# Two-layer kernel: three bf16 parts against two float32r halves in the softmax scores, arranged through DRAM or on TensorE

## The chip, the cores and the metric

The kernel runs on the eight cores of one Trainium2 chip, as one launch, and the cores don't exchange anything. The time is that of the slowest core in microseconds; a smaller one is better. A core has TensorE (PE; its weight loads are shown as PEld), VectorE (DVE), ScalarE (ACT), GpSimd (POOL) and SyncE (SP), which only issues transfers here. Each engine runs its own program; semaphores order them.

## The reference

2048 tokens of 128 channels pass two layers. Cut to what matters here:

```python
xn = layernorm(x)
x = x + L0_attn(xn) + L0_ffn(xn)     # softmax attention, 16 heads of 8, causal, over 2048 tokens;
                                     # ternary network 128 -> 512 -> 128 with relu squared
xn = layernorm(x)
x = x + L1_attn(xn) + L1_ffn(xn)     # L1_attn: linear attention, no softmax
# L0_attn: q, k, v = split(xn @ Wqkv + bqkv)
scores = einsum('bthd,bshd->bhts', q, k / sqrt(8)) + triu(-10000, 1)
out = einsum('bhts,bshd->bthd', softmax(scores), v) @ Wout + bout
# L1_ffn: h = x + attention(rmsnorm(x, g1)), again causal softmax, 16 heads of 8, rotated q and k
#         y = h + moe(rmsnorm(h, g2)), 8 experts of 384, the best 2 of each token
```

## The kernel before, in words

**Division.** Every core computes layer 0 for all tokens, since layer 1 needs keys and values of all. Of layer 1 it computes 256 tokens, every eighth.

**Layer 0's attention** ("a0") is 16 jobs: four chunks of 512 queries, in the order 3, 2, 1, 0, times four groups of four heads. A job has two passes over its scores.

- The first takes maxima, in *units*: TensorE multiplies 128 queries by up to 512 keys for two heads at once (L799; one head in rows 0 to 63 of the array, the other in 64 to 127), adds masks on the diagonal (L809), and one reduction of VectorE over both heads takes the maximum (L996). Units have two slots of two PSUM banks each. After the last unit of a job VectorE makes the negated maxima and splits each in two bf16 numbers; a *turn* transposes them (L815), VectorE copies the rows (L1021), and two DMAs of SyncE (L772) put them into rows 48 and 49 of the queries' operand `qs`; the keys' operand `ks` has ones there.
- The second pass is in *groups* of 128 keys: for each of the four heads TensorE computes scores, transposed, with the maximum subtracted by the two extra rows (L857), into one of three banks (`SRING = 3`), ScalarE takes the exponential (L928), GpSimd clears the corner of diagonal groups (L960), and TensorE multiplies by the values (L879, f32) into bank 7. A *move* (L949) by ScalarE ends the job, then `norm`, `flip` and `proj` units finish a chunk. There are 288 maximum units and 160 groups.

The network is woven in: `up` products (L890) into the three banks, relu (L938), a square on GpSimd, `down` products (L896).

**Operands.** An f32 score is made from bf16 parts. ScalarE writes the projected chunk as `flat` and as its bf16 part (L195), VectorE subtracts (L271), ScalarE rounds the rest (L200), VectorE makes the third part (L275). The product of two such numbers is summed over six part pairs, so a head of 8 dimensions has 48 contraction rows. SyncE writes the parts to DRAM, each as often as it is needed (L94), and reads them back with head, dimension and part along the partitions (L102). `PROJECTED` lists eight such operands, query or key by chunk; five come ahead of the attention, and three are split by VectorE between maximum units 7, 14 and 21 (`split_late`, L343). Layer 1 does the same with five key or query operands.

```python
Q_RUNS = ((0, False, 3), (1, False, 2), (2, False, 1))   # the queries' parts h h h m m l
K_RUNS = ((0, True, 3), (0, True, 2), (0, True, 1))      # the keys' parts    h m l h m h
```

**Layer 1's attention** ("a1") is four jobs of four heads for 256 own queries (48 maximum units, 64 groups); group t of 16 needs queries from 16t on. The scores of two heads share a bank, side by side, and one exponential (`HB = 2`), so there are 128 exponentials of 2 x 256 down to 2 x 16 columns.

**What sets the order.** The order of all events is worked out while the program is built: `Plan.merge` keeps one state with an assumed clock for each engine and takes the next event by rules (a special unit first, then by how much work VectorE and ScalarE have left). Each engine issues its instructions in that order, and waits by semaphore: TensorE for `unit_used` (a slot is free), `exped` (a bank is free, or probabilities are there), `max_loaded` (a job's maxima have landed).

## Time and profile before

| | us |
|---|---|
| median of 3 runs | 689.06 (685.66 to 689.79) |
| the profiled execution, its own time | 687.06 |
| its span, slowest core (core 6) | 685.2 |
| spans of the eight cores | 672.0 to 685.2 |
| TensorE busy, matmuls | 596.9 (87%) |
| TensorE busy, weight loads | 260.6 (38%) |
| VectorE busy | 506.6 (74%) |
| ScalarE busy | 403.0 (59%) |
| GpSimd busy | 122.3 (18%) |

The span runs from a core's first to its last instruction; the time of an execution has 1.9 us around it. Busy time of an engine is the sum in which at least one of its instructions ran. Matmuls overlap, so that a TensorE shown busy needn't be at its peak. "Granted clock" is the share of TensorE's full 2.4 GHz; 0.50 is 1.2 GHz. In rows of the trace, L996 is line 996 of the kernel before; `48*128 48x512` is a weight of 48 rows by 128 columns and a moving operand of 48 rows by 512 columns.

### The profile page before, as it was taken

The numbers are of one execution on the slowest core, as the hardware profiler recorded it, in microseconds if no ns is written. First come the engines' busy times: TensorE is split into PE (matmuls) and PEld (weight loads), VectorE is DVE, ScalarE is ACT, GpSimd is POOL, SyncE is SP. The second block draws the span as 40 slices with busy tenths as digits, with TensorE's granted clock in tenths as the row PEclk, the third lists the DMA queues.
The fourth block names the chain that finished last, engine by engine and source line by source line (L and its number), as shares of the span: only waits on it lengthen the run. The fifth ranks groups of instructions, "written<-read, shape, count | busy, mean of one in ns | idle before, by whom it ended". The sixth has DMA issues, their size and how long they took to land. (4 is left out here: it accounts for less than half of the span.)

```text
span 685.2 us, 12665 instructions; the slowest of 8 cores (672.0 to 685.2 us)
## 1 busy us (share of the span) xinstructions
PE 596.9 (87%) x4978; PEld 260.6 (38%) x4978; DVE 506.6 (74%) x780; ACT 403.0 (59%) x911; POOL 122.3 (18%) x167
## 2 busy tenths in 40 slices
PE   4679889999999999999999999989775249999698
PEld 1424432323222333232333344424644004456497
DVE  5778799899999988988888888551485267991254
ACT  3512158788877877888887787554135004665342
POOL 3764220101010011010011112243553000000000
PEclk9968799999999999999999999956998556999699
DMA  5995700000000000000000000000559950000000
GB/s 134 263 238 119 148 1 1 2 1 1 1 2 1 1 1 2 1 2 2 2 1 1 2 3 2 2 1 0 174 115 226 273 128 2 2 4 2 1 1 9
DMA packets 35540, 32.11 MB, mean 47 GB/s; under 512 B 7156, under 2 KB 33924, under 8 KB 35220
## 3 DMA queue, kind: packets, MB, share of 16 engines
q1 hardware_dynamic: 31560, 26.05, 15.8%
q10 hardware_dynamic: 3920, 5.24, 2.6%
q8 instruction: 40, 0.66, 0.4%
q14 instruction: 20, 0.16, 0.1%
HBM read 21.17 MB, written 9.96 MB: 45 GB/s over the span
## 5 line engine op out<-in xcount | busy, mean ns | idle before, releaser
L996 DVE TENSOR_REDUCE a_part_max<-psum 128x2 f32<-128x1024 f32 (+3 forms) x336 | 379.2, 1170 | 60.7 <-PE psum L809 36.6
L928 ACT ACTIVATE a_probs<-psum 128x512 f32<-128x512 f32 (+8 forms) x768 | 335.1, 521 | 137.2 <-PE psum L857 73.9
L879 PE MATMUL psum<-a_probs,values 128*9 128x512 f32 (+15 forms) x1792 | 180.9, 479 | 2.1 <-POOL a_probs L960 1.7
L857 PE MATMUL psum<-qs,ks 50*128 50x512 bf16 (+3 forms) x640 | 166.6, 362 | 6.4 <-ACT a_probs L928 3.8
L799 PE MATMUL psum<-ks,qs 48*128 48x512 bf16 (+3 forms) x640 | 135.8, 359 | 10.6 <-DVE a_part_max L996 6.4
L857 PEld LDWEIGHTS psum<-qs,ks 50*128 50x128 bf16 x640 | 45.8, 94 | 159.3 <-ACT a_probs L928 139.3
L960 POOL TENSOR_SCALAR_AFFINE_SELECT a_probs<-a_probs 128x512 f32<-128x512 f32 x64 | 40.8, 638 | 330.1 <-ACT a_probs L928 329.7
L799 PEld LDWEIGHTS psum<-ks,qs 48*128 48x128 bf16 x640 | 35.6, 94 | 52.7 <-DVE a_part_max L996 32.4
L879 PEld LDWEIGHTS psum<-a_probs,values 128*9 128x9 f32 x1792 | 27.4, 89 | 56.6 <-issue 40.5
L799 PE MATMUL psum<-ks,qs_own 48*128 48x512 bf16 x96 | 24.2, 472 | 27.8 <-issue 15.6
L809 PE MATMUL psum<-future,rows 64*128 64x128 bf16 (+2 forms) x384 | 36.2, 218 | 0.0
L1025 DVE RECIPROCAL a_rden<-psum 128x16 f32<-128x16 f32 (+1 forms) x20 | 4.9, 247 | 37.2 <-PE psum L820 37.1
L809 PEld LDWEIGHTS psum<-future,rows 64*128 64x128 bf16 x384 | 25.6, 96 | 8.3 <-issue 0.5
L938 ACT ACTIVATE hidden<-psum 128x512 f32<-128x512 f32 x16 | 9.6, 597 | 29.6 <-PE psum L890 29.6
L857 PE MATMUL psum<-qs_own,ks 50*128 50x256 bf16 (+15 forms) x256 | 25.7, 235 | 0.0
L820 PEld LDWEIGHTS psum<-ident,a_ctx_rows 128*128 128x128 f32 x144 | 19.7, 210 | 12.4 <-DVE a_part_max L996 8.0
L820 PE MATMUL psum<-ident,a_ctx_rows 128*128 128x36 f32 x144 | 21.7, 298 | 1.4 <-ACT a_ctx_rows L949 1.1
L890 PE MATMUL psum<-cols,fcT 128*128 128x512 f32 x32 | 22.6, 796 | 0.0
L943 ACT COPY a_down_out<-psum 128x128 f32<-128x128 f32 x16 | 4.2, 265 | 30.1 <-PE psum L896 30.1
L896 PE MATMUL psum<-projT,hidden 128*128 128x128 f32 x128 | 21.0, 319 | 1.0 <-DVE x L1049 0.8
L1622 ACT ACTIVATE moe_silu<-psum 128x256 f32<-128x256 f32 x24 | 9.0, 383 | 20.1 <-PE psum L1603 14.3
L1627 POOL TENSOR_SCALAR n_var<-n_var 128x2 f32<-128x2 f32 x1 | 0.2, 219 | 115.0 <-DVE n_var L1672 115.0
(206 smaller groups left out, 561.9 us busy)
## 6 DMA issues: line engine op xcount, KB each, us to landing
ks<-parts SPq DMA_DIRECT2D x16, 384.0 KB, 8.1
parts<-a_probs SPq DMA_DIRECT2D x8, 384.0 KB, 3.1
qs<-parts SPq DMA_DIRECT2D x8, 384.0 KB, 6.1
parts<-a_probs SPq DMA_DIRECT2D x8, 256.0 KB, 3.6
gates<-in_tables SPq DMA_DIRECT2D x1, 2048.0 KB, 9.7
parts<-parts SPq DMA_DIRECT2D x4, 384.0 KB, 5.5
gates<-in_wg ACTq DMA_DIRECT2D x1, 1536.0 KB, 12.5
ups<-in_wu ACTq DMA_DIRECT2D x1, 1536.0 KB, 18.5
```

The lines of the kernel that those rows point to most:

```text
L799: ins = pe.matmul(ps[:, bank + half, m * w:(m + 1) * w], qs[rows(half, False), cq, 2 * j + pr, i * P:(i + 1) * P], ks[rows(half, False), 2 ...
L809: ins = pe.matmul(ps[:, bank + half, 0:len(prs) * w].rearrange("p (m w) -> p m w", w=w)[:, :, masked + after:], c["rows64"][these, part], ...
L820: ins = pe.matmul(ps[:, bank, i * HR:(i + 1) * HR], ctx_rows[:, n % 2, i * P:(i + 1) * P], heads_of_rows, start=True, stop=True)
L857: ins = pe.matmul(bank[:, m, skip:W], ks[rows(half, True), 2 * j + pr, t * P:(t + 1) * P], qs[rows(half, True), cq, 2 * j + pr, skip:W], s ...
L879: ins = pe.matmul(ps[32 * g:32 * g + D + 1, O0, skip:W], values[:, t, HQ * j + g, :], probs[:, k % RING, g % 2, g // 2, skip:W], start=(t ...
L890: ins = pe.matmul(ps[:, bank_of(b), :], fcT[:, what * P:(what + 1) * P], cols[:, n * CH:(n + 1) * CH], start=True, stop=True)
L896: ins = pe.matmul(ps[:, bank_of(b), 0:P], relu[:, g, what * P:(what + 1) * P], projT[:, g, :], start=(g == 0), stop=(g == G - 1))
L928: act.activation(probs[:, k % RING, half, prs[0]:prs[-1] + 1, skip:W], ps[:, bank_of(b), :].rearrange("p (h q) -> p h q", h=HB)[:, :, skip:W],
L938: act.activation(relu[:, g, :], ps[:, bank_of(e), :], ACT.Relu).then_inc(exped, 1)
L960: pool.affine_select(out=corner, in_=corner, compare_op=ALU.is_ge, fill=0.0, base=0, pattern=[[0, 2], [0, 2], [1, masked]], channel_multip ...
L996: dve.tensor_reduce(part_max[live, b, :, kc].rearrange("p (h m i) -> p h m i", h=2, m=2)[:, :, prs[0]:prs[-1] + 1, i], ps[live, bank:bank ...
L1622: act.activation(silu[:, u % G, :], ps[:, u % G, 0:OWN], ACT.Silu).then_inc(silued, 1)
```

## The change

**Operands.** Each projected chunk is kept as two numbers, `high` (f32 rounded to the type float32r, by ScalarE, L301) and `low` (the rest, also float32r, by VectorE, L305). Three products are summed: high by high, high by low, low by high. A head then has 24 contraction rows, and two rows for the maxima make 26, which fit in a band of 32. Four heads stand side by side in the four bands.

**Arrangement.** Nothing goes to DRAM. `placed` multiplies, for each of four bands of an operand, a constant 0/1 matrix by `high` and another by `low` (two float32r matmuls of 512 columns, 32 rows); ScalarE copies the sum into `qs` or `ks`. The maxima go through a `turn` that is now an entry of the three banks: a unit matrix copies the operand, four small products add the maxima in their two rows, and ScalarE writes the operand back.

**Layer 1.** One head has a bank and an exponential, so there are 256 exponentials of 256 down to 16 columns. Diagonal masks come in four parts of 32 rows instead of two of 64.

**Order.** The columns, projections, placements and values of layer 0 become events of the plan. `Plan.best` keeps the 48 best states of a search with the same kind of assumed clock, instead of one. A product may be cut into two column pieces. The first unit of each head pair on a diagonal holds tiles of 256 and 128 keys of one pair, with two reductions. The copies of values, of `m1` and of the columns are ScalarE's; the bias of the values is folded through one product into the output bias.

The diff, cut to its core:

```diff
-Q_RUNS = ((0, False, 3), (1, False, 2), (2, False, 1))
-K_RUNS = ((0, True, 3), (0, True, 2), (0, True, 1))
+GROUPS, BAND = 4, P // 4
+PRODUCT_ROWS, SHIFT_ROWS = 3 * D, 2
+PLACED_ROWS = {Q_HIGH: (0, 1), Q_LOW: (2,), K_HIGH: (0, 2), K_LOW: (1,)}
...
+def placed(pe, target, place, high, low, y, band):
+
+    rows = slice(BAND * band, BAND * (band + 1))
+    pe.matmul(target, place[rows, 2 * y, :], high[rows], start=True, stop=False)
+    return pe.matmul(target, place[rows, 2 * y + 1, :], low[rows], start=False, stop=True)
...
+    def project_high(act, bank, u):
+        act.activation(high[:, u % HELD, :], ps[:, bank, :], ACT.Identity, bias=bias_of(u)).then_inc(high_made, 1)
+
+    def project_low(dve, bank, u):
+        dve.wait_ge(high_made, u + 1)
+        return dve.scalar_tensor_tensor(out=low[:, u % HELD, :], in0=ps[:, bank, :], scalar=bias_of(u), in1=high[:, u % HELD, :],
+                                        op0=ALU.add, op1=ALU.subtract)
...
-                    for half in range(2):
-                        row = 64 * half + SCORE_ROWS
-                        sp.dma_start(qs[row:row + SHIFT_ROWS, cq, 2 * j:2 * j + 2, :].rearrange("o b q -> o (b q)"),
-                                     max_rows[half * R:(half + 1) * R, n % 2, :]).then_inc(max_loaded[n % 2], 16)
...
-                for m, pr in enumerate(prs):
-                    ins = pe.matmul(bank[:, m, skip:W], ks[rows(half, True), 2 * j + pr, t * P:(t + 1) * P],
-                                    qs[rows(half, True), cq, 2 * j + pr, skip:W],
-                                    start=(m == 0), stop=not (masked and late_rows), skip_group_check=True)
...
+                band = rows(s, PRODUCT_ROWS + SHIFT_ROWS)
+                ins = pe.matmul(ps[:, bank_of(b), skip:W], ks[band, j, t * P:(t + 1) * P], qs[band, cq, j, skip:W],
+                                start=True, stop=not (masked and late_keys), skip_group_check=True)
...
+                if kind == "turn":
+                    cq, j = jobs[n]
+                    pe.wait_ge(neg_ready, n + 1)
+                    pe.matmul(ps[:, bank_of(b), 0:W], identr[:], qs[:, cq, j, :], start=True, stop=False, skip_group_check=True)
+                    for i in range(TQ):
+                        ins = pe.matmul(ps[:, bank_of(b), i * P:(i + 1) * P], max_parts[:, n % 2, i, :], identr[:],
+                                        start=False, stop=True, skip_group_check=True)
...
-                    act.activation(probs[:, k % RING, half, prs[0]:prs[-1] + 1, skip:W],
-                                   ps[:, bank_of(b), :].rearrange("p (h q) -> p h q", h=HB)[:, :, skip:W],
-                                   ACT.Exp).then_inc(exped, 1)
...
+                    if what == "turn":
+                        cq, j = jobs[n]
+                        act.copy(qs[:, cq, j, :], ps[:, bank_of(e), 0:W]).then_inc(exped, 1)
...
+    def best(self, begin, width, patience, spread, late):
+        beam, done = [self.first_state(begin)], None
+        while beam:
...
+            beam = [state for _, state in sorted(ahead.values(), key=lambda pair: pair[0])[:width]]
+        return done
```

**The order at three places.** First, TensorE in the front of layer 0. L362 and L295 are the projections, L369 the values (its columns are now an event further on), L354 and L247 transposes, L799/L809 and L810/L822 maxima with masks. Before:

```order
L354 MATMUL psum<-ident,xn 128x128 x4
L362 MATMUL psum<-cols,wqkv 128x512
L354 MATMUL psum<-ident,xn 128x128 x4
L369 MATMUL psum<-wqkv,cols 128x128 x4
L362 MATMUL psum<-cols,wqkv 128x512
L369 MATMUL psum<-wqkv,cols 128x128 x4
L362 MATMUL psum<-cols,wqkv 128x512
L369 MATMUL psum<-wqkv,cols 128x128 x4
L389 MATMUL psum<-v,fbT 16x128
L369 MATMUL psum<-wqkv,cols 128x128 x4
L362 MATMUL psum<-cols,wqkv 128x512 x3
L799 MATMUL psum<-ks,qs 128x128 x4
```

and then the first maximum. Of the change, from the program's start:

```order
L247 MATMUL psum<-ident,xn 128x128 x4
L295 MATMUL psum<-cols,wqkv 128x512
L295 MATMUL psum<-cols,p_wk 128x512
L88 MATMUL psum<-p_high,place 128x512
L89 MATMUL psum<-p_low,place 128x512
L88 MATMUL psum<-p_high,place 128x512
L89 MATMUL psum<-p_low,place 128x512
L247 MATMUL psum<-ident,xn 128x128 x4
L810 MATMUL psum<-ks,qs 128x256 x2
L810 MATMUL psum<-ks,qs 128x128 x2
L822 MATMUL psum<-future,rows 128x256 x2
L822 MATMUL psum<-future,rows 128x2x96 x2
```

The first maxima now stand behind two projections and the placements of one band each, where they stood behind five of eight projections (all eight on TensorE's own list) and the values. On SyncE there stood, of the change there is nothing:

```order
L159 DMA wo<-in_Wout 128x128
L162 DMA ks<-in_ones 2x16384 x2
L94 DMA parts<-a_probs 128x3x512
L94 DMA parts<-a_probs 128x2x512
L94 DMA parts<-a_probs 128x512
L94 DMA parts<-a_probs 128x3x512
L94 DMA parts<-a_probs 128x2x512
```

and so on for eight operands; L102 waits for the L94 of its operand.

Second, ScalarE where layer 1's attention begins (L928 and L957 are the exponentials, the DMAs load experts). Before:

```order
L1780 DMA ups<-in_wu 128x8x384
L1781 DMA downs<-in_wd 128x24x128
L928 ACTIVATE a_probs<-psum 128x512 x2
L928 ACTIVATE a_probs<-psum 128x2x240 x2
L928 ACTIVATE a_probs<-psum 128x2x224 x2
L928 ACTIVATE a_probs<-psum 128x2x208 x2
```

Of the change:

```order
L1828 DMA ups<-in_wu 128x8x384
L1829 DMA downs<-in_wd 128x24x128
L969 CAST qs_own<-psum 128x256
L957 ACTIVATE a_probs<-psum 128x256 x4
L957 ACTIVATE a_probs<-psum 128x240 x4
L957 ACTIVATE a_probs<-psum 128x224 x4
```

The cast is the turn of the first job, a DMA of SyncE before; two exponentials over two heads each have become four over one.

Third, TensorE at the end of layer 0 (L857 and L870 scores, L879 and L893 products, L890 up and L896/L909 down, L820/L831 norm, L825/L836 flip, L842/L854 proj). Before:

```order
L857 MATMUL psum<-qs,ks 128x128 x4
L890 MATMUL psum<-cols,fcT 128x512
L879 MATMUL psum<-a_probs,values 9x256 x4
L879 MATMUL psum<-a_probs,values 9x128 x4
L890 MATMUL psum<-cols,fcT 128x512
L820 MATMUL psum<-ident,a_ctx_rows 128x36 x4
L890 MATMUL psum<-cols,fcT 128x512
L825 MATMUL psum<-ident,a_ctx_tok 128x128 x4
L890 MATMUL psum<-cols,fcT 128x512
L842 MATMUL psum<-wo,a_ctx_cols 128x128 x4
L896 MATMUL psum<-projT,hidden 128x128 x16
```

Of the change:

```order
L870 MATMUL psum<-qs,ks 128x384 x3
L893 MATMUL psum<-a_probs,values 9x512 x4
L870 MATMUL psum<-qs,ks 128x256 x4
L870 MATMUL psum<-qs,ks 128x128 x4
L893 MATMUL psum<-a_probs,values 9x384 x4
L893 MATMUL psum<-a_probs,values 9x256 x4
L893 MATMUL psum<-a_probs,values 9x128 x4
L909 MATMUL psum<-projT,hidden 128x128 x4
L831 MATMUL psum<-ident,a_ctx_rows 128x36 x4
L909 MATMUL psum<-projT,hidden 128x128 x4
L836 MATMUL psum<-ident,a_ctx_tok 128x128 x4
L854 MATMUL psum<-wo,a_ctx_cols 128x128 x4
```

The four up products have moved ahead of this place, and the sixteen down matmuls stand in four runs of four among the last scores, products, norm and flip, instead of behind the proj. Behind the last maximum of layer 0 there stood 60 scores, 5 moves, 4 up and 5 down, and there stand 53, 4, 2 and 4.

## Rows read from the trace of the kernel before

**Rows 1.** The slowest core: us from first to last instruction, mean granted clock.
```profile
core 6: 685.2 us, clock 0.900
```

**Rows 2.** Busy us of each engine (count) by stretch; last: granted clock, DMA share, GB/s.
```profile
0.00:88.50 88.50, 64.22 (x260) 31.65 (x260) 64.43 (x112) 25.14 (x47) 46.31 (x56) 0.83 0.74 174
88.50:431.00 342.50, 332.55 (x2807) 110.44 (x2803) 306.97 (x345) 274.90 (x596) 33.73 (x54) 0.99 0.01 2
431.00:485.00 54.00, 49.02 (x317) 20.67 (x309) 18.16 (x84) 27.31 (x73) 19.55 (x30) 0.72 0.01 1
485.00:543.30 58.30, 32.57 (x162) 24.68 (x164) 32.23 (x88) 17.60 (x34) 21.08 (x26) 0.82 0.77 204
543.30:569.90 26.60, 13.96 (x64) 2.61 (x61) 18.88 (x21) 0.00 (x0) 0.00 (x0) 0.50 0.56 143
569.90:641.00 71.10, 68.66 (x1183) 38.34 (x1181) 45.44 (x65) 44.38 (x132) 0.00 (x0) 0.93 0.01 2
```

**Rows 3.** Groups of the whole run: busy us, mean ns | idle before, releasers.
```profile
L996 DVE TENSOR_REDUCE a_part_max<-psum 128x2 f32<-128x1024 f32 x256 | 301.4, 1221 | 27.1 <-PE psum L799 21.1 <-PE psum L809 3.7
...
L799 PEld LDWEIGHTS psum<-ks,qs 48*128 48x128 bf16 x640 | 35.6, 94 | 52.7 <-DVE a_part_max L996 32.4 <-issue 13.2 <-DVE fcT L1036 1.5
...
L820 PEld LDWEIGHTS psum<-ident,a_ctx_rows 128*128 128x128 f32 x144 | 19.7, 210 | 12.4 <-DVE a_part_max L996 8.0 <-issue 4.3
```

**Rows 4.** VectorE's timeline at its first maxima: start us, us, row, [idle before <-releaser].
```profile
35.76 5.91 DVE L996 TENSOR_REDUCE a_part_max<-psum 128x4 f32<-128x512 f32 x6 [3.90 <-PE psum L809]
```

**Rows 5.** TensorE's timeline: an up product, and a late stretch of layer 1.
```profile
63.54 1.12 PE L890 MATMUL psum<-cols,fcT 128*128 128x512 f32 x2
...
602.15 0.23 PE L857 MATMUL psum<-qs_own,ks 50*128 50x48 bf16 x4
...
602.27 0.39 PE L799 MATMUL psum<-ks,qs_own 48*128 48x512 bf16 x2
602.48 0.39 PE L809 MATMUL psum<-late_columns,rows 64*128 64x512 bf16 x2
602.80 0.35 PE L879 MATMUL psum<-a_probs,values 128*9 128x96 f32 x8
603.09 0.23 PE L857 MATMUL psum<-qs_own,ks 50*128 50x32 bf16 x4
```

**Rows 6.** Groups of 0 to 88.5 us, ScalarE, then VectorE.
```profile
L195 ACT ACTIVATE p_flat<-psum,bias 128x512 f32<-128x512 f32 x4 | 2.8, 688 | 4.7 <-PE psum L362 4.6
...
L271 DVE TENSOR_TENSOR p_rest<-p_flat,a_probs 128x512 f32<-128x512 f32 x8 | 6.8, 845 | 3.2 <-ACT a_probs L195 3.2
L275 DVE TENSOR_TENSOR a_probs<-p_rest,a_probs 128x512 bf16<-128x512 f32 x8 | 5.8, 728 | 0.4
...
L300 DVE TENSOR_TENSOR values<-psum,bias_v 128x512 f32<-128x512 f32 x4 | 2.7, 683 | 0.3 <-PE psum L369 0.3
...
L1036 DVE SCALAR_TENSOR_TENSOR fcT<-psum,gate,fcT 128x512 f32<-128x512 f32 x1 | 0.8, 751 | 0.0
```

**Rows 7.** The stretch 100 to 150 us, columns as in rows 2.
```profile
100.00:150.00 50.00, 48.74 (x374) 13.66 (x369) 47.70 (x47) 41.45 (x86) 2.58 (x4) 1.00 0.01 1
```

**Rows 8.** Group of the maxima's row copies, 88.5 to 431 us.
```profile
L1021 DVE COPY a_max_rows<-psum 32x128 bf16<-32x128 bf16 x15 | 3.1, 207 | 1.9 <-PE psum L815 1.7
```

**Rows 9.** TensorE's timeline behind the last maxima of layer 0.
```profile
434.30 1.05 PE L820 MATMUL psum<-ident,a_ctx_rows 128*128 128x36 f32 x8 [0.29 <-ACT a_ctx_rows L949]
435.29 1.05 PE L879 MATMUL psum<-a_probs,values 128*9 128x512 f32 x8
...
455.07 1.89 PE L879 MATMUL psum<-a_probs,values 128*9 128x512 f32 x8
```

**Rows 10.** VectorE's timeline at the first maxima of layer 1.
```profile
543.33 9.42 DVE L996 TENSOR_REDUCE a_part_max<-psum 64x2 f32<-64x1024 f32 x8 [14.35 <-PE psum L809]
```

**Rows 11.** Groups of ScalarE, 569.9 to 641 us.
```profile
L928 ACT ACTIVATE a_probs<-psum 128x256 f32<-128x256 f32 x8 | 2.7, 381 | 0.6 <-PE psum L863 0.6
...
L928 ACT ACTIVATE a_probs<-psum 128x32 f32<-128x32 f32 x8 | 1.2, 196 | 1.4 <-PE psum L863 1.2
```

More of the change, by code:

```diff
@@ new lines, in __init__ @@
+        self.pieces = []
+        for k, (_, (t, skip, masked)) in enumerate(self.groups):
+            cuts = [skip, width] if width - skip < 2 * piece else [skip, skip + piece, width]
+            self.pieces += [(k, low, high) for low, high in zip(cuts, cuts[1:])]
+        self.whole_group = {k: m + 1 for m, (k, _, high) in enumerate(self.pieces)}
+        self.maxima = [(n, unit) for n, (cq, j) in enumerate(self.jobs) for unit in units_of[cq]]
+        self.last_max_of = {n: f for f, (n, _) in enumerate(self.maxima)}
```

1312 lines of the change are left out of this document (672 added, 640 removed).

## The prediction

> **What bounds the kernel now.** I first read the cores: the slowest core ran 685.2 us [rows 1], and the execution took 687.06, 0.3% under the 689.06 median of the runs. Then busy time by stretch [rows 2], with borders taken from the timelines. It shows five regimes. A, 0 to 88.5: VectorE is busy 64 of 88.5 us and the DMA engines 74%: operands are made, written to DRAM, read back. B, 88.5 to 431: VectorE 307 of 342.5 us (90%), ScalarE 275 (80%), TensorE recorded 97% but with overlapping matmuls. VectorE is the nearest bound, ScalarE is close behind. C, 431 to 485: maxima are finished; the last jobs run as a chain TensorE, ScalarE, GpSimd, TensorE. D and E, 485 to 569.9: layer 1's operands, then its first maxima. F, to 641: exponentials of layer 1. G: experts, untouched.
>
> The bound of B is the row of reductions of 1024 scores, 256 at 1221 ns [rows 3] (32 of them in F), with the narrower ones beside them. Every score needs one reduction element and one exponential before as after; so B can shrink only by idle time.
>
> **A (88.5 to 75).** Gone: the DRAM round trip. VectorE's first maximum stands at 35.76, after 3.90 us idle: its own preparation was finished at 31.9 [rows 4]. In its place come 32 placements (two matmuls each) on TensorE and 32 copies on ScalarE. TensorE before job 0's maxima are done: by the new order, 28 whole-array f32 steps (4 column sets, 8 projections, 4 values, 6 up, 4 down, 2 weight turns) at about 1.1 us [rows 5]: 31 us. 64 placement streams of 512 columns: their price isn't in the trace; two bf16 streams in one row group start 0.21 us apart [rows 5], so about 0.22 each, 14 us. 31 maxima of two streams side by side, at 0.25 with their masks: 8 us. Sum 53 us. At the clock granted in A now, 0.83 [rows 2], 64; it starts at 9 to 10 when the first columns exist: 74 to 75. VectorE's own work is less: 64.4, minus eight splits (6.8 + 5.8), minus values 2.7 [rows 6], plus eight `low` parts at 0.75 (as L1036, [rows 6]): 55, and three casts fall away too. ScalarE: some 54 operations of 512 columns at 0.6 to 0.7, as one of this size and kind now has 0.69 [rows 6]: 34. So TensorE sets it: **-13**. Bounds: full clock, 62; half clock throughout (as in E, [rows 2]), 9 + 106 = 115. I take what this stretch has now, since the new work there is as dense as the old.
>
> **B (342.5 to 340).** VectorE: of the 307, 15 row copies of maxima go (3.1, [rows 8]); the first unit of each head pair is now two reductions, a 512 and a 256 element one, where one unit held both pairs: 1.9 us per job becomes about 2.2, +4.5. 308 us. ScalarE: 275 + 15 turns at 0.6 (they took a DMA before) + the up and down copies moved from C = about 290; the placements fell in A. At today's 90% it is 342; the best stretch now, 100 to 150, holds 95%, 47.70 of 50 [rows 7], which would be 325. ScalarE has 83% there: 349. Both must be kept fed from three score banks and two maximum slots. The searched order and the missing DMA wait help; the price of single-pass f32 loads hurts. I take 340: **-2.5**, between 325 and 362 (ScalarE at its present 80%).
>
> **C (54 to 44).** After the last maximum now stand 60 exponentials, 5 moves, 4 up, 5 down. In the new order: 53, 4, 2, 4. Five job ends in 54 us are 11 us each, of which ScalarE works half [rows 2]; 7 scores and one move fewer is 3 us, two f32 up products, 1.12 each at full clock [rows 5] and near twice that where half the clock is granted, 4 us, and scores fetched ahead of the products (runs of ten) some 3. **-10**, between 0 and -16.
>
> **D (58.3 to 44).** VectorE ends its layer-1 preparation at 529.0 and then waits 14.35 us for the first score matmul, which waits for staged operands [rows 10]. The new preparation takes off VectorE five rest subtractions and five last ones (0.69 and up) and adds five low parts, so it ends no later; ScalarE gets 20 placements at 0.4 to 0.6 (11 us), and in 58.3 us it works only 17.6 [rows 2]. The first maximum follows directly: **-14**, between -8 and -20.
>
> **E (26.6 to 17.5).** The wait for staged keys goes, and the 3 us or so of the DMA that carries the first maxima back. 13 reductions at 1.2, 0.6 for the maxima's parts, 1.0 turn, 0.4 copy: 17.5. A turn is five f32 loads and 768 columns, bounded by 0.5 and 1.6. **-9**, to -5 if masks in 32-row groups (three streams instead of two, at half clock) outlast the reduction.
>
> **F (71.1 to 86).** This is the edit that costs. Two heads now share an exponential of up to 512 columns, 128 in all, and ScalarE is busy 44.4 us [rows 2]; the change makes it 256, one head each, 256 to 16 columns. By busy over count, 256 columns cost 0.34 us and 32 cost 0.15 [rows 11]: 0.24 x 256 = 62 us, +18 on ScalarE. On TensorE, a late group with a maximum takes 0.94 us: 0.12 four scores and masks, 0.53 the maximum, 0.29 products [rows 5]; it is the pace now, while 26 of the 71 us of ScalarE are free. The scores' bf16 loads (94 ns, [rows 3]) become four-byte ones. The nearest row, f32 loads of 128 columns, has 210 ns [rows 3], and eight passes with 36 columns take 1.05 us [rows 9] at full clock, 0.13 each, nearly all load. If they don't overlap, four scores cost up to 0.5 instead of 0.1: +25 over 64 groups, the masked maxima +3. If they do, nothing. Every score also occupies a whole bank out of three. I take **+15**, between 0 and +40: half of the load price, and the smaller exponentials filling idle time.
>
> The Trainium skill ("TensorE: Matmul & The Clock Gate", section "Weight-path perf modes — Fast Weight Load (FWL) and DoubleRow") says that fast weight load needs 128 weights and a type other than FP32. It speaks against this change, and our two load rows agree in direction, 94 against 210 ns. Taken fully, F would be the upper bound and the total 25 us more than the forecast.
>
> **Sum:** -13 - 2.5 - 10 - 14 - 9 + 15 = -33.5; 687.06 - 33.5 = 653.6. Against the median (0.3% higher) **655 us**.
>
> **The rivals.**
> 1. *f32r streams like f32* (slower). f32 takes 1.1 us for 512 columns where bf16 takes 0.22 [rows 5]. B's 128 score quads and about 122 double pairs at 1.05, and 128 products at 1.05 [rows 9] with the narrow ones and norms (25), need 420 us of TensorE, 80 over VectorE; with A and F some 120: 775. It decides from about 0.7 us per 512. Against it: the types are treated apart. Chance 0.04.
> 2. *Four-byte weight loads set the pace* (slower). One load after another at 0.13 to 0.21 us: F +40 instead of +15, and B's 576 scores and as many maximum loads take 75 to 100 us more TensorE time, of which TensorE's recorded 97% leaves perhaps 75 hidden: +25. Total 655 + 50 = 705. It decides where a load costs over 0.1 us more than now and doesn't overlap. This is the skill's rule as a mechanism here. For: 210 against 94 ns. Against: other row groups may load side by side. 0.10.
> 3. *The clock falls.* B is granted 0.99 of 2.4 GHz, C 0.72 as a mean of both levels, E 0.50, which is 1.2 GHz [rows 2]: the grant is low where TensorE waited between bursts. If four-way scores leave such gaps in B, a product takes 1.89 instead of 1.05 [rows 9]; B +35: 690. For: less work per stretch. Against: F had 0.93 with small matmuls. 0.07.
> 4. *The search buys nothing*, ScalarE stays at 80% and becomes the bound: B 362: 677. 0.12.
> 5. *All ends well*: B at 95%, 325, and F unchanged: 625. 0.12.
>
> **How the numbers follow.** The forecast has 0.55, itself between 635 and 680. I take the range from 622 to 697: it holds rivals 3 to 5 and leaves out 1 and 2 and the forecast's edges, 0.18. A measurement here can tell about 1% (682 to 696 is "same"). Faster: 0.53 of the forecast, rival 5, rival 4 for the larger part: 0.75. Same: rest of these and rival 3: 0.11. Slower: rivals 1 and 2: 0.14.
>
> **What would show it.** A: the first exponential at 75 to 80, not 94. B: VectorE at 90 to 92%, ScalarE at 85%. C: last maximum to end of layer 0 in 44 us. D: VectorE goes from preparation into maxima without 14 us idle. F: 256 exponentials, 62 us busy, in 86 us. Wrong if f32r score rows show several times the bf16 durations, if the granted clock in B is under 0.9, or if placements stall VectorE in A beyond 90 us.

## The result, and where the time went

| | before | after |
|---|---|---|
| median | 688.96 us (685.66 to 689.79, 4 runs) | 839.39 us (836.08 to 843.96, 4 runs) |
| profiled execution | 687.06 | 836.08 |
| span, slowest core | 685.2 (core 6) | 834.3 (core 1) |
| its mean granted clock | 0.900 | 0.732 |

The change makes the kernel slower by 22%: the ratio is 1.222, 95% interval 1.213 to 1.232. The forecast was 655 us, faster, with a range to 697. It was wrong in sign and far outside its range. All times here are of executions in which neither die of the chip ran slower than the other; where an edit had only one such execution, its one time is given.

Busy time by stretch, the kernel before, with the borders now set by events: first exponential, last maximum of layer 0, its last output, first maximum and first exponential of layer 1, its last exponential. Columns as in [rows 2].

```profile
0.00:93.85 93.85, 67.34 (x295) 33.78 (x297) 69.15 (x120) 25.75 (x48) 47.88 (x58) 0.84 0.70 165
93.85:430.82 336.97, 329.25 (x2768) 108.30 (x2768) 302.18 (x337) 274.18 (x594) 32.17 (x51) 0.99 0.01 2
430.82:480.44 49.62, 45.39 (x285) 17.03 (x278) 18.23 (x84) 26.38 (x70) 17.85 (x26) 0.69 0.00 1
480.44:543.33 62.89, 36.41 (x194) 28.32 (x196) 32.23 (x89) 18.66 (x38) 22.79 (x29) 0.83 0.72 190
543.33:569.92 26.59, 13.95 (x64) 2.63 (x61) 18.90 (x21) 0.00 (x0) 0.00 (x0) 0.50 0.56 142
569.92:637.65 67.73, 66.66 (x1169) 36.98 (x1167) 44.89 (x62) 44.01 (x131) 0.00 (x0) 0.95 0.01 2
```

The same stretches of the kernel after:

```profile
0.00:98.80 98.80, 80.20 (x334) 46.13 (x336) 56.86 (x104) 36.81 (x66) 38.35 (x48) 0.71 0.12 30
98.80:518.12 419.32, 414.27 (x3274) 181.63 (x3273) 306.73 (x354) 294.56 (x630) 44.19 (x67) 0.80 0.00 1
518.12:576.17 58.05, 53.09 (x284) 29.86 (x283) 18.16 (x84) 24.35 (x63) 15.72 (x26) 0.60 0.00 1
576.17:645.57 69.40, 49.29 (x208) 33.39 (x208) 27.97 (x84) 26.07 (x47) 20.51 (x26) 0.75 0.20 56
645.57:663.32 17.75, 13.07 (x62) 5.33 (x63) 15.89 (x17) 1.13 (x4) 0.88 (x1) 0.59 0.84 266
663.32:785.68 122.36, 118.24 (x1235) 79.54 (x1234) 47.92 (x61) 57.82 (x262) 0.00 (x0) 0.54 0.01 2
```

Call them A to F. Against before they took +5, +82, +8, +7, -9 and +55 us; with +1 in the experts that is the 149 us of the two profiled executions. B and F carry 92% of it.

Now read TensorE's work, not its busy time: length times granted clock, in us of full clock (idle time counts in it too). B: 337.0 x 0.99 = 334 before, 419.3 x 0.80 = 335 after. F: 67.7 x 0.95 = 64 before, 122.4 x 0.54 = 66 after. The whole span: 617 before, 611 after. **TensorE had nearly as much to do as before; it did it at a lower clock.** I use this product below as "work". It comes out somewhat low where the clock is low, since not all of a matmul's time gets longer at half clock (1.90 us against 1.05 in the timeline below, less than double); runs 3 to 5 give the size of that.

The other rows agree. VectorE's reductions took the same 1221 ns each, 303.6 us for 256, as in [rows 3], but now waited 100 us for TensorE (groups of the whole run after; busy us, mean ns, idle before and its releasers):

```profile
L1041 DVE TENSOR_REDUCE a_part_max<-psum 128x2 f32<-128x1024 f32 x256 | 303.6, 1221 | 100.2 <-PE psum L810 74.5 <-PE psum L822 23.5
...
L870 PEld LDWEIGHTS psum<-qs,ks 26*128 26x128 f32 x640 | 96.4, 215 | 137.5 <-ACT a_probs L957 105.9 <-issue 22.0 <-ACT hidden L979 2.1
L810 PEld LDWEIGHTS psum<-ks,qs 24*128 24x128 f32 x640 | 71.3, 218 | 57.2 <-DVE a_part_max L1041 46.3 <-issue 8.9 <-DVE a_ctx_tok L1073 0.4
```

The two lower rows are the weight loads of scores and maxima, 215 and 218 ns where the bf16 ones had 94. And TensorE's timeline after shows both levels of the clock, near 306 us and near 329:

```profile
304.56 1.90 PE L893 MATMUL psum<-a_probs,values 128*9 128x512 f32 x8
306.38 0.79 PE L870 MATMUL psum<-qs,ks 26*128 26x512 f32 x2
...
327.76 1.05 PE L893 MATMUL psum<-a_probs,values 128*9 128x512 f32 x8
328.74 0.50 PE L810 MATMUL psum<-ks,qs 24*128 24x512 f32 x2
328.74 0.50 PE L870 MATMUL psum<-qs,ks 26*128 26x512 f32 x2
329.17 1.12 PE L903 MATMUL psum<-cols,fcT 128*128 128x512 f32 x2
```

Eight product streams take 1.90 at 1.2 GHz and 1.05 at 2.4. At full clock four float32r streams of 512 columns (two maxima, two scores, each in its own band) take 0.43 us from their start to the start of what follows; the same four in bf16 take 0.36 in run 1 (303.53 to 303.89). What one float32r stream takes by itself is seen in run 2, below.

One warning for readers of clocks. Core 7 is listed with a clock of 1.00 from 24 to 72 us, core 1 with 0.50, but both reach their first exponential within 1.3 us of each other, and a float32r stream lasts 0.79 us in both, against 0.50 at full clock. A clock change can be missing from the records; the length of a known instruction tells. For B such a length agrees with the listed clocks: the mean of the same 864 product matmuls (`128*9 128x512`) is 600 ns in the kernel before (0.99) and 724 ns after (0.80), and 651, 810 and 1007 ns in the runs with 40, 32 and 26 rows below (0.91, 0.72, 0.54).

### The profile page after: what moved, and what is told of

It reads as the page before. It is cut to its first block and busy times, and to the rows that moved or that the text cites. A ratio compares the mean times of both kernels' runs of the same rounds, so it can differ in the third digit from the quotient of the medians.

```text
span 834.3 us, 14050 instructions; the slowest of 8 cores (810.8 to 834.3 us)
## 1 busy us (share of the span) xinstructions
PE 767.0 (92%) x5604; PEld 410.1 (49%) x5604; DVE 494.6 (59%) x771; ACT 454.8 (55%) x1101; POOL 121.3 (15%) x169
## 5 line engine op out<-in xcount | busy, mean ns | idle before, releaser
L1041 DVE TENSOR_REDUCE a_part_max<-psum 128x2 f32<-128x1024 f32 (+2 forms) x368 | 383.7, 1082 | 148.0 <-PE psum L810 74.5
L957 ACT ACTIVATE a_probs<-psum 128x512 f32<-128x512 f32 (+17 forms) x896 | 351.2, 465 | 171.5 <-PE psum L870 108.1
L893 PE MATMUL psum<-a_probs,values 128*9 128x512 f32 (+15 forms) x1792 | 219.0, 584 | 0.9 <-ACT a_probs L957 0.6
L870 PE MATMUL psum<-qs,ks 26*128 26x512 f32 (+3 forms) x640 | 215.0, 523 | 4.8 <-ACT a_probs L957 3.4
L810 PE MATMUL psum<-ks,qs 24*128 24x512 f32 (+3 forms) x640 | 163.7, 516 | 0.6 <-ACT ks L273 0.3
L870 PEld LDWEIGHTS psum<-qs,ks 26*128 26x128 f32 x640 | 96.4, 215 | 137.5 <-ACT a_probs L957 105.9
L810 PEld LDWEIGHTS psum<-ks,qs 24*128 24x128 f32 x640 | 71.3, 218 | 57.2 <-DVE a_part_max L1041 46.3
L893 PEld LDWEIGHTS psum<-a_probs,values 128*9 128x9 f32 x1792 | 32.2, 96 | 59.2 <-issue 41.7
L870 PE MATMUL psum<-qs_own,ks 26*128 26x256 f32 (+15 forms) x256 | 57.5, 453 | 2.6 <-ACT a_probs L957 1.9
L870 PEld LDWEIGHTS psum<-qs_own,ks 26*128 26x128 f32 x256 | 39.8, 278 | 25.3 <-ACT a_probs L957 20.6
L822 PE MATMUL psum<-future,rows 32*128 32x64 bf16 (+5 forms) x768 | 48.8, 242 | 0.0
L810 PE MATMUL psum<-ks,qs_own 24*128 24x512 f32 x96 | 39.0, 758 | 5.5 <-DVE a_part_max L1041 5.1
L822 PEld LDWEIGHTS psum<-future,rows 32*128 32x128 bf16 x768 | 34.7, 114 | 10.8 <-issue 7.0
L831 PE MATMUL psum<-ident,a_ctx_rows 128*128 128x36 f32 x144 | 25.7, 332 | 3.0 <-DVE a_ctx_tok L1073 1.9
L831 PEld LDWEIGHTS psum<-ident,a_ctx_rows 128*128 128x128 f32 x144 | 23.9, 248 | 8.5 <-issue 3.9
L822 PE MATMUL psum<-late_columns,rows 32*128 32x512 bf16 (+1 forms) x128 | 27.4, 505 | 0.0
L810 PEld LDWEIGHTS psum<-ks,qs_own 24*128 24x128 f32 x96 | 17.2, 293 | 14.6 <-DVE a_part_max L1041 11.9
```

Source lines behind the costliest of these rows:

```text
L810: ins = pe.matmul(ps[:, bank + half, begin:begin + w], qs[band, cq, j, i * P:(i + 1) * P], ks[band, j, kc * CH:kc * CH + w], start=(begin ...
L822: ins = pe.matmul(target, c["rows32"][band, part], late, start=False, stop=(part, hidden) == masked[-1], skip_group_check=True)
L831: ins = pe.matmul(ps[:, bank, i * HR:(i + 1) * HR], ctx_rows[:, n % 2, i * P:(i + 1) * P], heads_of_rows, start=True, stop=True)
L870: ins = pe.matmul(ps[:, bank_of(b), skip:W], ks[band, j, t * P:(t + 1) * P], qs[band, cq, j, skip:W], start=True, stop=not (masked and lat ...
L893: ins = pe.matmul(ps[32 * g:32 * g + D + 1, O0, low:high], values[:, t, HQ * j + g, :], probs[:, k % RING, g, low:high], start=(t == low = ...
L957: act.activation(probs[:, k % RING, s, skip:W], ps[:, bank_of(b), skip:W], ACT.Exp).then_inc(exped, 1)
```

## The experiments

Theory A: matmuls with 24 to 26 contraction rows, in place of 48 and 50, leave TensorE at the lower clock. Theory B: the four-byte type does (its loads, or the type itself). Each run is a kernel with one edit; where an output is not the reference's, the expectation says what is left out.

**Run 1, the type.** In scores and maxima of the kernel after:

```diff
+def upper(ap):
+    return ap.bitcast(BF16).rearrange("p (c two) -> p c two", two=2)[:, :, 1]
-... ks[band, j, t * P:(t + 1) * P], qs[band, cq, j, skip:W], ...
+... upper(ks[band, j, t * P:(t + 1) * P]), upper(qs[band, cq, j, skip:W]), ...
```

> The changed kernel, but the matmuls of scores and maxima read only the upper 16 bits of each number, as bf16 (columns 4 bytes apart, so the weights and the streams have the same places, rows and counts; the output loses the lower bits). Theory A (few rows: a matmul of 24 to 26 contraction rows keeps so little of the array at work that the clock is granted at half): the type does not matter, the mean clock stays at 0.73 to 0.80 and the time at 820 to 845 us. Theory B (the four-byte type: weight loads of 215 ns against 94, or streams that cost more, or a type that the clock is gated for): weight loads fall towards 100 ns, the clock rises to about 0.9 and the time falls under 740 us. Mixed: loads fall but the clock does not, 800 to 830.

766.3 us, ratio to before 1.117 (1.105 to 1.128). Its weight loads, its B and its F:

```profile
L875 PEld LDWEIGHTS psum<-qs,ks 26*128 26x128 bf16 x640 | 43.6, 95 | 147.3 <-ACT a_probs L962 128.5 <-issue 7.0 <-ACT hidden L984 2.5
```

```profile
96.78:475.19 378.41, 366.80 (x3274) 128.29 (x3271) 303.89 (x354) 291.25 (x630) 44.16 (x67) 0.86 0.01 1
...
612.59:718.02 105.43, 100.36 (x1235) 50.86 (x1231) 47.72 (x61) 57.24 (x262) 0.00 (x0) 0.53 0.01 2
```

Between the two theories: the type is worth 73 of the 150 us. The loads went back to 95 ns; the work fell by 10 us in B (325) and 10 in F (56), and the clock of B rose from 0.80 to 0.86. F stayed at half clock with a type of two bytes, so the type alone is not the cause.

**Run 2, more rows in the scores of after.**

```diff
-                band = rows(s, PRODUCT_ROWS + SHIFT_ROWS)
+                band = slice(0, P)
```

> The changed kernel with one edit: each score matmul of both layers contracts all 128 rows instead of its head's 26 (the number of instructions, columns and banks is the same; a score is then the sum over four heads, so the output is not the reference's). Theory A (few rows lower the clock): the mean clock rises over 0.85, and the time falls, though scores in different row groups can no longer run side by side, to 720 to 780 us. Theory B (type or weight loads): the clock stays near 0.75 and the time at 835 us or above, 850 to 880, since side by side running is lost.

982.1 us, ratio 1.431 (1.419 to 1.442). B of its slowest core:

```profile
98.19:579.52 481.33, 480.79 (x3278) 219.04 (x3276) 312.31 (x354) 310.36 (x631) 44.06 (x67) 0.96 0.00 1
```

The clock rose to 0.96 as theory A has it, and the time got worse, which I had not expected: B's work went from 335 to 462 us. Of the 640 scores of layer 0, 53 stand behind B; 127 us over 587 is 0.22 us each, about a whole stream. My reading is that in the changed kernel a score's stream runs almost free beside streams of other bands, and over all rows it cannot. Two such scores, and one alone:

```profile
302.09 0.73 PE L870 MATMUL psum<-qs,ks 128*128 128x512 f32 x2
...
305.79 0.49 PE L870 MATMUL psum<-qs,ks 128*128 128x512 f32 x1
```

The second float32r stream of 512 columns adds 0.24 us to the first, where f32 takes 1.1 and bf16 0.21 [rows 5]. And F, with scores over all rows:

```profile
714.02:931.26 217.24, 216.85 (x1239) 129.68 (x1239) 48.43 (x61) 74.99 (x262) 0.00 (x0) 0.52 0.00 1
```

There the clock did not rise at all (0.52, against 0.54): in layer 1 more rows in the scores are no cure. Scores of 128 rows stand there between masks of 16 rows and maxima of 24.

**Runs 3 to 5, fewer rows in the kernel before.** The one edit, here for 24 rows in maxima and 26 in scores; for 40 and 32 rows it is the same line with that number for both:

```diff
-        return slice(64 * half, 64 * half + SCORE_ROWS + (SHIFT_ROWS if shifted else 0))
+        return slice(64 * half, 64 * half + 24 + (SHIFT_ROWS if shifted else 0))
```

> The kernel before with one edit: maxima contract 24 rows of each half instead of 48, scores 26 instead of 50 (bf16, same columns, order, loads, exponentials; a score is then incomplete and has no maximum subtracted, so the output is not the reference's). Theory A (few rows lower the clock): the clock in the stretch 88 to 431 us falls from 0.99 to 0.8 or less and the time rises to 760 us or more. Theory B: nothing changes, 680 to 692 us at a mean clock of 0.90.

> The kernel before with scores and maxima that contract 40 rows of each half instead of 50 and 48 (incomplete scores, without the maximum subtracted). Halves of 64 rows, as before. If the clock follows the count of rows: it falls, to 0.6 to 0.9 in layer 0's middle, 720 to 850 us. If only the narrower tile of the array (32 rows and under) mattered in the run with 24 and 26 rows: no change, 680 to 692 us.

> The same with 32 rows, the fullest use of a tile of 32. If the count of rows sets the clock: between the run with 26 and 24 rows (953 us) and the one with 40. If the tile's size does: about 953 us as with 26 and 24. If neither the tile nor the count but the missing maximum or the values of the scores slowed that run: 953 for all three of 26, 32 and 40.

B in the three (26 rows, 32, 40):

```profile
96.79:627.75 530.96, 529.55 (x2763) 124.70 (x2761) 307.10 (x337) 282.64 (x593) 32.13 (x51) 0.54 0.00 1
```

```profile
95.25:525.20 429.95, 426.45 (x2762) 111.13 (x2760) 303.63 (x337) 278.26 (x593) 32.14 (x51) 0.72 0.01 1
```

```profile
94.68:453.29 358.61, 350.87 (x2768) 112.59 (x2768) 302.37 (x337) 275.02 (x594) 32.16 (x51) 0.91 0.01 2
```

| rows in scores (maxima) | time | B | clock in B | work in B |
|---|---|---|---|---|
| 50 (48), the kernel before | 689 | 337 | 0.99 | 334 |
| 40 | 708.0 | 359 | 0.91 | 326 |
| 32 | 855.0 | 430 | 0.72 | 310 |
| 26 (24) | 951.4 | 531 | 0.54 | 287 |

The type, the order, the instructions and their columns are those of before. 40 rows, which leave the maximum out as well, cost only 19 us, which speaks against the values of the scores as the cause; run 7 changes no value at all. In B the clock falls step by step with the rows. The table has the slowest core; over the eight cores of each execution the clock in B was 0.99, 0.91 to 0.99 (under 0.99 on seven), 0.72 to 0.83 and 0.54 to 0.60. This is theory A, shown for B in the other kernel. (0.72 is a mean of the two levels: in slices of 15 us that core had 0.50 from 100 to 250 us and 1.00 from 340 to 505.)

The same instructions measure 334 us of work at 0.99 and 287 at 0.54: by so much the product comes out low. At 0.80 it would be some 317 for the kernel before, by the table (an estimate); the kernel after has 335. So of the 82 us of B some 20 are more work and some 60 are the clock.

F in the same three runs (26 rows, 32, 40) does not follow the rows:

```profile
764.22:900.96 136.74, 136.65 (x1165) 55.46 (x1168) 45.97 (x62) 51.30 (x131) 0.00 (x0) 0.52 0.00 1
```

```profile
668.09:804.54 136.45, 136.36 (x1165) 54.92 (x1168) 45.95 (x62) 51.39 (x131) 0.00 (x0) 0.53 0.01 1
```

```profile
590.43:658.60 68.17, 67.11 (x1169) 37.00 (x1167) 44.98 (x62) 44.13 (x131) 0.00 (x0) 0.94 0.01 2
```

It is 0.95 with 50 rows, 0.94 with 40, and then 0.53 and 0.52. Some 69 us of the times of the two lower lines of the table are this step, not the fall in B. The masks beside these scores have 64 rows in all four kernels; with 32 rows and fewer the scores no longer fill the same half of the array. Runs 12 and 13 take that up.

**Run 6, one head per bank in the kernel before.**

```diff
-        self.HB = CH // width
+        self.HB = 1
```

> The kernel before with one edit: in layer 1's softmax attention each head has its own bank and exponential, 256 of up to 256 columns in place of 128 of up to 2 x 256. ScalarE's work there grows from 44 to about 62 us. If my price for that stretch was right, it grows by 8 to 20 us and the time to 697 to 709; if idle time of ScalarE takes it up, 686 to 694. The mask matmuls on the diagonal double in number (each over 16 columns instead of 32), which could lower the clock there: then up to 720.

708.7 us, ratio 1.033 (1.024 to 1.042): at the top of what I expected. F took 90.4 us instead of 67.7, ScalarE was busy 56 us in it, not 62, and the clock was 0.76 instead of 0.95. Its work is 69 against 64. So of the 22.7 us most is clock again, not exponentials. (The edit also doubles the number of mask matmuls.)

**Run 7, zeros as rows in after.**

```diff
-                band = rows(s, PRODUCT_ROWS + SHIFT_ROWS)
+                band = rows(s, BAND)
-                            band = rows(2 * pr + half, PRODUCT_ROWS)
+                            band = rows(2 * pr + half, BAND)
```

> The changed kernel, but scores and maxima contract the whole band of 32 rows instead of 26 and 24; the added rows hold zeros, so that the output stays the reference's. Theory A (the clock follows how many rows the matmuls keep at work; the kernel before with half its rows fell from 0.99 to 0.54 in layer 0's middle): a quarter more rows raises the clock of that middle from 0.80 to 0.85 or more and the time falls to 770 to 825 us. If only rows with data count, or rows are not the cause: 835 to 842 us, clock as it was.

808.2 us, ratio 1.177 (1.167 to 1.186), 31 us less than after for six to eight rows of zeros a head. B:

```profile
94.49:493.23 398.74, 393.36 (x3274) 176.08 (x3273) 306.26 (x354) 293.76 (x630) 44.22 (x67) 0.86 0.00 1
```

0.86 instead of 0.80; over the eight cores 0.86 to 0.92 instead of 0.80 to 0.84. Rows of zeros raise the clock too. F stayed at 0.54.

**Runs 8 and 9, a filler in after.**

```diff
+                    pe.matmul(ps[:, bank, 0:512], c["rows32"][:, 0, :], c["rows32"][:].rearrange("p g c -> p (g c)")[:, 0:512],
+                              start=True, stop=True, skip_group_check=True)
                     begin = 0
                     for i, w in tiles:
```

> The changed kernel with a filler: ahead of each of the 288 + 48 maximum units one bf16 matmul of 128 rows, 128 columns of weights and 512 streamed columns, written into the unit's bank and then overwritten. Output unchanged. It adds 0.21 us each at full clock, some 70 us of TensorE in all. Theory A: the clock rises to 0.95 or more in layer 0's middle and to 0.8 or more in layer 1's attention, and more work takes less time: 750 to 800 us. Theory B (the time is TensorE's work at any clock, or the clock falls for another reason): 880 to 920 us.

> The same filler with 128 streamed columns instead of 512: some 20 to 30 us of added TensorE work. Theory A: the clock rises by less than with 512 columns, to between 0.80 and 0.95 in the middle of layer 0; 780 to 830 us. Theory B: 850 to 870 us.

1082.5 us (ratio 1.576, 1.550 to 1.601) and 1116.1 us (1.625). Both expectations of mine missed, and the smaller filler was the worse. In B the work rose from 335 to 433 and 381 us (628.1 us at 0.69, 667.9 at 0.57): the clock fell. TensorE's timeline with the filler of 128 columns (L806):

```profile
302.13 0.79 PE L872 MATMUL psum<-qs,ks 26*128 26x512 f32 x1
302.86 0.29 PE L806 MATMUL psum<-rows 128*128 128x128 bf16 x1
303.07 0.79 PE L812 MATMUL psum<-ks,qs 24*128 24x512 f32 x2
303.67 0.62 PE L872 MATMUL psum<-qs,ks 26*128 26x512 f32 x2
304.22 0.29 PE L806 MATMUL psum<-rows 128*128 128x128 bf16 x1
```

A score stands alone for 0.73 us until the filler starts, and the maxima wait 0.21 for the filler: what ran side by side in bands now runs one after the other. Matmuls over all 128 rows were added, and the clock fell all the same, from 0.80 to 0.69 and 0.57: theory A alone does not account for that. That the lost overlap is why is read from this timeline; runs 12 and 13 test a case like it.

**Run 10, the search.**

```diff
-                 search=(48, 500, 1.0), late=0, piece=CH):
+                 search=(6, 500, 1.0), late=0, piece=CH):
```

> The changed kernel with a search that keeps 6 states instead of 48, everything else alike. If the order of the search matters for the time or the clock, it differs by over 10 us from 839; if TensorE's work and its clock set the time whatever the order, 830 to 850 us.

847.5 us (843.1 and 851.9), ratio 1.234 (1.216 to 1.252), beside 1.222 (1.213 to 1.232) for after. The intervals overlap; the order is no large term here.

**Run 11, type and rows together.** The edits of runs 1 and 7.

> The changed kernel with both edits: scores and maxima read the upper 16 bits as bf16, over the whole band of 32 rows (the output loses the lower bits). The type alone took 839 to 766 us, the rows alone to 808. If both raise the same clock, the sum of the two is an upper bound of the gain: 735 to 755 us, with 0.90 or more in layer 0's middle. If the type had its effect through the loads' time alone, rows still add theirs: the same. If the clock of the type run is limited by something else than rows: 760 to 770.

783.0 us: above both ranges, and no better than the type alone. In its profile two cores ended at 745 us with a clock of 0.83, the slowest at 781.3 with 0.724. The same program thus had both, and one execution doesn't settle whether the two effects add.

**Run 12, one mask in the kernel before.** The change's own form of the diagonal mask in layer 1, done alone:

```diff
-                    these = slice(64 * half, 64 * half + 64)
-                    for part in range(2):
-                        ins = pe.matmul(bank[:, :, skip:skip + masked], c["rows64"][these, part], late_rows(these, part, HB),
-                                        start=False, stop=part == 1, skip_group_check=True)
+                    these = slice(64 * half, 64 * half + masked)
+                    ins = pe.matmul(bank[:, :, skip:skip + masked], late_rows(these),
+                                    c["rows64"][these, 0, 0:masked] ... .to_broadcast([masked, HB, masked]),
+                                    start=False, stop=True, skip_group_check=True)
```

> The kernel before with one part of the change alone: the mask of a diagonal score group in layer 1 is one matmul of 16 rows (keys as the weights' columns) instead of two of 64 rows. Output unchanged. 128 matmuls fewer in a stretch where TensorE is the pace: about 0.05 to 0.07 us each, 6 to 9 us less, 678 to 683 us. If fewer rows cost it the clock there (0.95 now): the same or slower, up to 710.

752.1 us (751.5 and 752.7), above both of my ranges. 128 matmuls fewer, and F nearly doubled:

```profile
571.22:701.97 130.75, 130.61 (x1038) 50.65 (x1041) 46.12 (x62) 51.25 (x131) 0.00 (x0) 0.53 0.01 1
```

**Run 13, the same mask over 64 rows** (`these = slice(64 * half, 64 * half + 64)`, 48 of the rows zero):

> As the run with one mask matmul of 16 rows, but that one is over 64 rows, 48 of them zero, so that it has the size of tile of the scores beside it. Output unchanged. If the change of tile between scores and masks lowered the clock: back to 0.95 in that stretch and 678 to 688 us. If the missing 128 matmuls of 64 rows did: it stays near 0.53 there, 740 to 755 us.

686.1 us, ratio 0.9975 (0.9945 to 1.0004); F:

```profile
567.83:636.14 68.31, 66.67 (x1043) 33.48 (x1040) 44.80 (x62) 44.01 (x131) 0.00 (x0) 0.91 0.01 2
```

TensorE's timeline in run 12, four scores of 16 columns with their two masks:

```profile
602.00 0.22 PE L857 MATMUL psum<-qs_own,ks 50*128 50x16 bf16 x2
602.14 0.20 PE L862 MATMUL psum<-rows,late_rows 16*128 16x32 bf16 x1
602.28 0.22 PE L857 MATMUL psum<-qs_own,ks 50*128 50x16 bf16 x2
602.43 0.20 PE L862 MATMUL psum<-rows,late_rows 16*128 16x32 bf16 x1
602.57 0.61 PE L799 MATMUL psum<-ks,qs_own 48*128 48x512 bf16 x2
```

And in run 13:

```profile
600.78 0.22 PE L857 MATMUL psum<-qs_own,ks 50*128 50x16 bf16 x4
600.84 0.18 PE L862 MATMUL psum<-rows,late_rows 64*128 64x32 bf16 x2
601.24 0.39 PE L799 MATMUL psum<-ks,qs_own 48*128 48x512 bf16 x2 [0.21 <-DVE a_part_max L996]
```

With masks of 16 rows between scores of 50 each step starts 0.14 us behind the last one, 0.57 us for all; with masks of 64 rows the scores and masks overlap and TensorE is free at 601.03, after 0.25. So it was the size of the mask, not the missing matmuls. Two things changed with that size: the rows, and whether mask and score take the same part of the array (its "tile", here a half of 64 rows, or a band of 32). The run with 32 rows in the scores has it the other way round, small scores between masks of 64 rows, and steps in the same way, 0.15 us:

```profile
700.46 0.21 PE L857 MATMUL psum<-qs_own,ks 32*128 32x16 bf16 x2
700.61 0.23 PE L863 MATMUL psum<-late_rows,rows 64*128 64x32 bf16 x2
700.77 0.22 PE L857 MATMUL psum<-qs_own,ks 32*128 32x16 bf16 x2
```

With 40 rows, still of the masks' size, F had 0.94. The four runs together point to the mixing of sizes as the cause; none changes the size without the rows, so it is not shown by itself. The Trainium skill says ("TensorEngine Tiling (Array Packing)", section "Key Properties") that changing the tiling mode, and not just the tile, drains TensorE. The trace agrees, and shows what hangs on it here: a clock of 0.53 instead of 0.91, and 131 us instead of 68.

**Runs 14 to 17, can either kernel be mended?** Run 14, the padding of the kernel before:

```diff
-        return slice(64 * half, 64 * half + SCORE_ROWS + (SHIFT_ROWS if shifted else 0))
+        return slice(64 * half, 64 * half + 64)
...
+            sp.dma_start(ks[rest], ones[0]).then_inc(ones_placed, 16)
+            sp.dma_start(qs[rest].rearrange("p n j q -> p (n j q)"), ones[1]).then_inc(ones_placed, 16)
```

> The kernel before with scores and maxima over all 64 rows of their half; rows 50 to 63 are zeros, loaded once (1 MB more at the start and 64 KB in layer 1). Output unchanged. If rows count even as zeros: the clock in the tail of layer 0 (0.69 to 0.75) and in layer 1's attention (0.95) rises, 675 to 688 us, less what the loads cost. If only rows with data count: 686 to 692.

693.0 us, 1.006 (1.003 to 1.009). B 334 at 1.00, F 65.6 at 0.99, but the first exponential at 106.9 instead of 93.9, behind the added loads.

Run 15, this and the mask of run 13:

> Both of the above. The padded rows should hold the clock up that the missing masks let fall: layer 1's attention in 60 to 66 us where before has 68, 672 to 685 us in all. If it falls to half clock all the same: 735 to 750.

694.6 us, 1.010 (1.006 to 1.013). F 64.9 at 0.98, hardly more than run 14 had; I had expected 672 to 685 in all.

Run 16, the mask of run 13 and the padding in layer 1 alone:

> The kernel before with one 64-row mask matmul per diagonal score in layer 1, and with scores and maxima over 64 rows in layer 1 only; the zeros are loaded behind layer 0's operands, where SyncE has nothing to do. Output unchanged. Layer 1's attention should take 65 us as in the run with everything padded, instead of 68, and nothing else change: 682 to 687 us, a ratio of 0.993 to 0.998. If the gain there is noise: 1.000.

691.1 us, 1.004 (1.001 to 1.007). F 65.6 as hoped, the first exponential at 98.8 instead of 93.9, so the gain was paid elsewhere again. No version beat the kernel before; run 13 is level with it.

Run 17, the kernel after with bands of 32 rows in scores, maxima and layer 1's masks:

> The changed kernel with full bands of 32 rows in scores, maxima and also in the masks of layer 1's scores (16 rows before). Output unchanged. With scores and maxima alone padded it took 808 us, with layer 1's attention at 0.54 all the same. If the masks decide it: that stretch rises over 0.6 and the time to under 795; if not, 800 to 812.

804.4 us, F at 0.54 as before: the rows of the masks are not what holds it there. Scores, maxima and masks all have one size of tile in this run, so mixing among them is not what holds it either.

## Why the prediction was wrong

- **B, -2.5 forecast, +82 measured.** The step that failed is the assumption under it, that VectorE and ScalarE stay the bound ("the best stretch now, 100 to 150, holds 95%"), which carries the clock of 0.99 over to the new matmuls. TensorE's work was little more than before, 335 against some 317 at a like clock; at 0.80 it became the bound, and VectorE and ScalarE, 90% and 80% busy in [rows 2], were busy 73% and 70%. I costed the new matmuls by columns and loads, and never asked what they do to the clock, though [rows 2] had a stretch at 0.50 and one at 0.72.
- **F, +15 forecast, +55 measured.** The same step failed: 0.54 instead of 0.95. The work is 66 against 64, but 66 at half clock stands for more at full clock. Run 1, also at half clock, has 56, so the type alone is 10 us of work; at the clock of before the whole term would have been some +10 (an estimate from these), inside my 0 to 40. ScalarE was busy 57.8 us, less than my 62. The rest, some 45 us, is the clock.
- **Rival 3 had the falling clock, but the wrong cause, place and size.** It gave 690 us and 0.07. It expected gaps in which TensorE waits; there are almost none (its waits in B are 3.3 us in all). It priced B alone, at +35, and argued against itself that layer 1 keeps 0.93 with small matmuls; that is where it lost 55.
- **Rival 2, four-byte loads.** The loads went from 94 to 215 ns, as the row of 210 [rows 3] had it, and the type as a whole costs 73 us, some 20 of work and the rest clock, where the rival gave 50. The Trainium skill ("TensorE: Matmul & The Clock Gate", section "Weight-path perf modes — Fast Weight Load (FWL) and DoubleRow") gives fast weight load to types other than FP32 only; run 1, with loads of 95 ns in bf16, agrees, if float32r is counted with FP32. Rival 1 is refuted: float32r takes 0.24 us for 512 columns (run 2), not 1.1.
- **A, -13 forecast, +5 measured.** VectorE's first maximum stands at 22.15 instead of 35.76, so the round trip through DRAM was removed as said. But VectorE then waits for each pair of maxima, and the stretch ran at 0.71 (0.50 from 24 to 72) where I took 0.83. My bound for half clock throughout, 115, held; the term that failed is today's clock for a new mix, and the waits between maxima were not priced.
- **C, -10 forecast, +8.** The counts of events were as read from the order; the clock was 0.60 instead of 0.69. The gain was not there at a better clock either: run 1 took 50.5 us in C at 0.76, against 49.6 before.
- **D, -14 forecast, +7.** Here the clock is at most a part of it (0.75 against 0.83 over a stretch in which TensorE is busy 49 of 69 us; the projection shown took 3.71 us at half clock and takes 1.88 at full). VectorE does go from preparation straight into maxima, at 645.57, but the preparation itself grew into one chain:

```profile
598.82 1.20 PE L89 MATMUL psum<-low,place 32*128 32x512 f32 x2
600.80 3.71 PE L1306 MATMUL psum<-ups,wf 128*128 128x512 f32 x4 [0.78 <-ACT ks L1403]
```

```profile
604.55 0.69 DVE L1490 SCALAR_TENSOR_TENSOR flat<-psum,gates 128x512 f32<-128x512 f32 x1 [7.89 <-PE psum L1306]
```

  (TensorE's timeline after, then VectorE's.) The projection of the next keys (L1306) stands on TensorE behind the placements and their copies out of the same two banks (L1403), and VectorE waits 7.89 us for it; it has three such waits, 6.5 to 7.9 us, and a fourth of 7.55 for the projection behind the last placements (L1372). I had summed each engine's work and left out that a placement holds the banks of the next projection. This is read from the trace, not tested.
- **E, -9 forecast, -9 measured**, and the two waits that the term named are gone: VectorE is busy 15.9 of 17.8 us.
- **The search** (rival 4) could not show: VectorE and ScalarE were no longer the bound it was made for, and run 10 differs by 8 us at most.

What stays open: how type and rows share the loss in B (run 11 is undecided), and what holds the changed kernel's F at half clock; it stayed there in runs 1, 2, 7 and 17. That fewer rows lower the clock is shown for layer 0, in the kernel before and, by runs 2 and 7, in the changed one. In B, too, the step from 40 to 32 rows changes the size of tile, so only the steps from 50 to 40 and from 32 to 26, and run 7, are of rows alone. For layer 1 it is not shown: in the kernel before, F went with the size of tile and not step by step with the rows, and in the changed one neither more rows nor one size for all helped.

## What to carry to other kernels

A tuned kernel's clock is part of its budget. Before replacing matmuls by ones that use fewer rows, a wider type or another tile size, find the stretches where TensorE is nearly always busy and work out the time at half clock; about half the contraction rows, with a wider type, saved no stream time here and cost 22%. Mixing tile sizes between dependent small matmuls can cost more than the matmuls saved (run 12: 128 fewer, 63 us more): pad the small one with rows of zeros to its neighbour's size. And compare length times clock, before against after: if it is nearly equal, look at the clock first, and remember that the product comes out low at half clock.

## What the runs showed of the hardware

- With the same instructions, order and columns in bf16, the clock in a dense stretch was 0.99 with 50 and 48 contraction rows, 0.91 with 40, 0.72 with 32, 0.54 with 26 and 24. Rows of zeros count: 26 to 32 rows raised 0.80 to 0.86 in the changed kernel.
- In layer 1's attention of the kernel before it did not fall step by step with the rows, but all at once where scores and masks no longer had one size of tile: 0.95 with 50, 0.94 with 40, 0.53 with 32 and 0.52 with 26, beside masks of 64 rows; and 0.53 with 50 beside masks of 16.
- A busy TensorE does not by itself have the full clock: in layer 1's attention it stayed at 0.52 to 0.54 for over 100 us with TensorE 95 to 100% busy (the kernel after, the one before with 26 and 32 rows, runs 1, 2, 7, 12 and 17).
- A float32r stream of 512 columns takes 0.24 us, nearly what bf16 does (0.21); its weight loads take 215 ns against 95.
- With a mask of 16 rows between scores of 50, or of 64 between scores of 32, each next one starts 0.14 or 0.15 us later; a mask of 64 rows beside scores of 50 overlaps.
- A whole-array bf16 matmul put among banded ones added 0.4 us of work with 512 columns (98 us for 256 of them in B) and 0.2 with 128 (46 us), and lowered the clock; a stream of 512 columns alone is 0.21.
